# The recommender's attention kernel with its first table rows made on VectorE, shorter idle work, earlier copies, samples in output order and an earlier table load

**Profile.** How to read it: one execution, slowest core, us unless ns; L and a number is a source line. 1 busy time by engine, 2 the same in 40 slices (tenths; PEclk the granted TensorE clock), 3 DMA queues, 4 the chain that set the end, 5 groups by cost and what they waited for, 6 DMA issues and landing times.

```text
span 194.5 us, 4583 instructions
## 1 busy us (share of the span) xinstructions
PE 178.0 (92%) x1900; PEld 84.6 (44%) x1900; DVE 139.8 (72%) x179; ACT 125.7 (65%) x226; POOL 99.6 (51%) x113
## 2 busy tenths in 40 slices
PE   4999849778897999999999999999999999999692
PEld 5999312122332323343434333433435343559660
DVE  4022456664499994969988699979699986979740
ACT  7701455675768696797778796786976687560632
POOL 2477777777777777777777777777000000000000
PEclk9999987999999999999999999999999999999999
DMA  1321111110011141111141111511001300000000
GB/s 18 57 33 30 27 27 27 29 30 24 24 32 27 30 78 32 30 27 27 37 72 27 27 30 27 77 34 28 11 0 17 40 3 0 5 0 3 3 0 0
DMA packets 16565, 5.10 MB, mean 26 GB/s; under 512 B 14548, under 2 KB 14881, under 8 KB 16545
## 3 DMA queue, kind: packets, MB, share of 16 engines
q0 software_dynamic: 3328, 3.41, 7.1%
q1 hardware_dynamic: 12980, 1.40, 5.5%
q10 hardware_dynamic: 237, 0.01, 0.1%
HBM read 3.77 MB, written 0.00 MB: 19 GB/s over the span
## 4 chain that ended last, share of the span: by engine, by line
PE 63%; DVE 6%; ACT 3%; issue 1%; DVEq 0%
PE z_ps L372 32%; PE s_ps L386 17%; PE g_ps L409 5%; PE tr_ps L349 4%; DVE prod L673 1%; PE z_ps L499 1%; ACT hid L551 1%; PE tr_ps L409 1%; PE tr_ps L357 1%; ACT L605 1%; DVE pooled_i L720 1%; PE z_ps L513 1%; DVE pooled L741 1%; DVE pooled_i L735 0%; PE g_ps L504 0%
## 5 line engine op out<-in xcount | busy, mean ns | idle before, releaser
L333 POOL DMA_INDIRECT emb<-in_L_rec_emb_table,rows_all x104 | 98.4, 947 | 36.2 <-issue 31.4
L551 ACT ACTIVATE hid<-z_ps,att_bias 128x872 f32<-128x872 f32 (+1 forms) x96 | 90.3, 989 | 37.8 <-PE z_ps L372 37.4
L673 DVE TENSOR_TENSOR prod<-tr_ps,emb_t 128x2496 f32<-128x2496 f32 x32 | 88.2, 2755 | 31.1 <-ACT emb_t L523 15.6
L372 PE MATMUL z_ps<-prod,att_w 64*64 64x436 f32 (+1 forms) x768 | 84.6, 549 | 8.9 <-DVE prod L675 7.6
L372 PEld LDWEIGHTS z_ps<-prod,att_w 64*64 64x64 f32 x768 | 23.7, 133 | 46.3 <-issue 24.3
L386 PE MATMUL s_ps<-hid,att_d_slide 128*32 128x325 f32 x512 | 41.7, 444 | 0.0
L386 PEld LDWEIGHTS s_ps<-hid,att_d_slide 128*32 128x32 f32 x512 | 13.4, 109 | 31.7 <-issue 19.4
L522 ACT COPY emb_t<-tr_ps 128x208 f32<-128x208 f32 x32 | 10.9, 339 | 14.3 <-PE tr_ps L349 14.3
L349 PEld LDWEIGHTS tr_ps<-ident,emb 128*128 128x128 f32 x64 | 6.6, 141 | 14.3 <-issue 14.2
L349 PE MATMUL tr_ps<-ident,emb 128*128 128x128 f32 x64 | 12.5, 294 | 0.0
L409 PE MATMUL g_ps<-att_diag,emb 128*64 128x104 f32 x192 | 11.2, 258 | 0.0
(11 more groups left out here) (103 smaller groups left out, 91.7 us busy)
## 6 DMA issues: line engine op xcount, KB each, us to landing
emb<-in_L_rec_emb_table,rows_all POOLq DMA_INDIRECT x104, 2.4
att_diag<-att_compact SPq DMA_DIRECT2D x16, 63.4 KB
w_sb<-in_L_rec_w SPq DMA_DIRECT2D x1, 128.0 KB
w_sb<-in_L_rec_w SPq DMA_DIRECT2D x1, 77.0 KB
b_sb<-in_L_rec_b SPq DMA_DIRECT2D x3, 0.5 KB
sx_main<-in_r_sx SPq DMA_DIRECT2D x1, 42.2 KB
att_w<-in_L_rec_att_w_W SPq DMA_DIRECT2D x2, 16.0 KB, 2.1
att_bias<-in_L_rec_att_w_b SPq DMA_DIRECT2D x2, 0.2 KB, 2.3
```

What stands on the lines that cost most here:

```text
L333: nc.gpsimd.indirect_dma_start(emb[:, 2 * v + kk, h, :], None, table.rearrange("f v d -> (f v) d"), bass.IndirectOffsetOnAxis(ap=rows_all[ ...
L372: mm = nc.tensor.matmul(z_ps[kk * A:(kk + 1) * A, 2 * (n % 2) + h, 0:width], att_w2[rows, :], cols[rows, kk, lo:lo + width], start=True, s ...
L551: nc.scalar.activation(hid[:, u % HID_RING, :, lo:lo + width], z_ps[:, 2 * (n % 2):2 * (n % 2) + 2, 0:width], ACT.Relu, bias=att_bias[:, : ...
L673: nc.vector.tensor_tensor(slot[:, :, 0:NFULL].rearrange("p x (s i) -> p x s i", i=F), left, right, ALU.mult).then_inc(prod_ready, 1)
```

**Starting point.**

| what | value |
|---|---|
| median of 3 runs (lowest to highest) | 195.98 us (195.84 to 199.93) |
| the profiled execution | 196.32 us, span 194.5 us |
| busy: TensorE, VectorE, ScalarE, GpSimd | 178.0, 139.8, 125.7, 99.6 us |
| TensorE busy from 50 to 174 us | 122.21 of 124.00 us |
| TensorE busy from 36 to 50 us | 10.16 of 14.00 us |
| granted clock of TensorE: 27 to 30 us, 30 to 33 us, all other stretches | 0.68, 0.76, 1.00 |
| gathers | 104, one every 1.25 us, median 2.4 us from issue to landing |
| idle products: 22 from 9.78 us, 14 from 17.18 us | 7.35 us, 3.29 us |
| turns of units 0 to 6 begin at | 16.96, 22.13, 27.75, 33.44, 39.05, 44.67, 50.28 us |
| last statistics (bn_aggr) | 182.63 us, for 0.26 us |

**Computes.**

```python
B, F, V, D, A, ND = 512, 26, 12500, 64, 64, 13
embeds = emb_table[jnp.arange(F)[None, :], sx]          # (512, 26, 64)
i1, i2 = np.triu_indices(F, k=1)                        # 325 pairs of fields
bi = embeds[:, i1, :] * embeds[:, i2, :]
a = relu(einsum('bpd,da->bpa', bi, att_w_W) + att_w_b)
scores = einsum('bpa,ao->bpo', a, att_d_W) + att_d_b
w = softmax(scores, axis=1)
att_out = sum(w * bi, axis=1)                           # (512, 64)
x = concatenate([att_out, dx], axis=-1)                 # 77 features
mu = mean(x, axis=0); var = mean((x - mu) ** 2, axis=0)
x = (x - mu) * rsqrt(var + EPS) * bn_gamma + bn_beta
x = relu(x @ w1 + b1); x = relu(x @ w2 + b2); x = relu(x @ w3 + b3)
out = sigmoid(x @ wf + bf)
```

**Patch.** The first rows of the fields (field number times 12,500) are no longer brought in by twelve one-row products for the spare slots and two for the main ones. GpSimd writes running numbers on all 104 partitions, VectorE makes the remainder by 26 of each and from it the first row, and one product adds all of them; one second product adds and turns all clipped values. The idle products before the first turn are 20, not 22. In ScalarE's order the copies of place "A" (units 1, 3 and 5) stand before the first relu of their pair of units, not behind it. The samples are laid out so that each half of the cores' columns is a run of 256 samples in output order: values, dense features and probabilities then move in one piece for each half, and both transfers of the spare values are issued by ScalarE, both of the main values by SyncE. The load of the square root's table is asked for behind the last exponentials.

Left out of the diff below: the constants that only check sizes, the declarations of semaphores, and waits whose count follows the number of copies.

```diff
@@ -94,12 +93,13 @@
         dx_rows = sb("dx_rows", [128, 2 * H, FEA])
-        main_i = sb("main_i", [1, C, F], I32)
-        run_i = sb("run_i", [1, EXTRA, F], I32)
-        main_base = sb("main_base", [1, C, Q])
-        run_base = sb("run_base", [1, KM, SPARE])
-        spare_is = sb("spare_is", [1, SPARE, C, Q])
-        ones = sb("ones", [1, H * KM])
+        main_i = sb("main_i", [NG, C, F], I32)
+        run_i = sb("run_i", [NG, C, SPARE], I32)
+        run_quot = sb("run_quot", [NG, C, SPARE], I32)
+        run_rem = sb("run_rem", [NG, C, SPARE])
+        run_wrap = sb("run_wrap", [NG, C, SPARE])
+        first_rows = sb("first_rows", [NG, C, Q])
         zero = sb("zero", [128, 1])
         sx_main = sb("sx_main", [NG, C, F], I32)
         sx_spare = sb("sx_spare", [NG, C, SPARE], I32)
...
@@ -198,7 +197,7 @@
         prob_ready = sem("prob_ready")
         stored = sem("stored")
-        WARM_GATHER, WARM_PROD, WARM_SOFTMAX, WARM_NORM = 22, 14, 12, 18
+        WARM_GATHER, WARM_PROD, WARM_SOFTMAX, WARM_NORM = 20, 14, 12, 18
         N_ATT, N_DENSE = 16 * 7, 16 * 12
...
@@ -235,22 +234,14 @@
             quad, m = slice(Q * c, Q * c + F), 4 * (BLOCKS[b][1] - BLOCKS[b][0])
             copy(att_diag[quad, b % 2, 0:m, c, :], att_compact[quad, 0:m, :]).then_inc(ready, 16)
-        def spare_sx(lo, hi):
-            rows = sx[lo * NG * SPARE // F:hi * NG * SPARE // F, :].rearrange("(c e) f -> c (e f)", c=hi - lo)
+        def main_sx(h):
+            return sx[h * BH:h * BH + MAIN_COLS, :].rearrange("(g c) f -> g c f", c=C)
+        def spare_sx(h):
+            rows = sx[h * BH + MAIN_COLS:(h + 1) * BH, :].rearrange("(c e) f -> c (e f)", c=C)
             return rows.rearrange("c (g q) -> g c q", q=SPARE)
-        def out_main(h):
-            return out[N_EXTRA:B].rearrange("(s a n) -> a s n", s=NS, a=H)[h:h + 1]
-        def out_extra(h):
-            return out[0:N_EXTRA].rearrange("(t a e) -> a t e", a=H, e=EXTRA)[h:h + 1]
-        def prob_main(h):
-            return prob[:, h * BH:h * BH + MAIN_COLS].rearrange("a (s n) -> a s n", s=NS)
-        def prob_extra(h):
-            return prob[:, h * BH + MAIN_COLS:(h + 1) * BH].rearrange("a (t e) -> a t e", e=EXTRA)
         feat_h = feat[:, :].rearrange("p (h n) -> p h n", h=H)
...
@@ -266,8 +257,9 @@
         @block.sync
         def _(sp):
-            sp.dma_start(sx_main[:, :, :], sx[N_EXTRA:B, :].rearrange("(g c) f -> g c f", c=C)).then_inc(main_loaded, 16)
-            sp.dma_start(sx_spare[:, 0:2, :], spare_sx(0, 2)).then_inc(spare_loaded, 16)
+            for h in range(H):
+                g = slice(h * NS * KM, (h + 1) * NS * KM)
+                sp.dma_start(sx_main[g, :, :], main_sx(h)).then_inc(main_loaded, 16)
             for h in range(H):
                 p = h * D
                 sp.dma_start(att_w2[p:p + D, :], att_w).then_inc(att_loaded, 16)
...
@@ -305,17 +297,16 @@
                 for c in range(C):
                     diag_piece(sp.dma_start, b, c, diag_ready)
-            sp.wait_ge(prob_ready, 1)
-            sp.dma_start(out_main(0), prob_main(0)).then_inc(stored, 16)
-            sp.dma_start(out_extra(0), prob_extra(0)).then_inc(stored, 16)
-            sp.wait_ge(prob_ready, 2)
-            sp.dma_start(out_main(1), prob_main(1)).then_inc(stored, 16)
-            sp.wait_ge(stored, 16 * 2 * H)
+            for h in range(H):
+                sp.wait_ge(prob_ready, h + 1)
+                sp.dma_start(out[h * BH:(h + 1) * BH].rearrange("(a n) -> a n", a=1),
+                             prob[:, h * BH:(h + 1) * BH]).then_inc(stored, 16)
+            sp.wait_ge(stored, 16 * H)
         @block.gpsimd
         def _(pool):
+            nc.gpsimd.iota(run_i[:, :, :], pattern=[[0, C], [1, SPARE]], base=0, channel_multiplier=SPARE).then_inc(iota_made, 1)
             nc.gpsimd.iota(main_i[:, :, :], pattern=[[0, C], [V, F]], base=0, channel_multiplier=0).then_inc(iota_made, 1)
-            nc.gpsimd.iota(run_i[:, :, :], pattern=[[0, EXTRA], [V, F]], base=0, channel_multiplier=0).then_inc(iota_made, 1)
             nc.gpsimd.memset(ident[:, :], 0.0).then_inc(consts_made, 1)
             nc.gpsimd.memset(eps_sb[:, :], EPS).then_inc(consts_made, 1)
             pool.wait_ge(consts_made, 2)
...
@@ -325,7 +316,7 @@
             for m, v in enumerate(MAIN_AT):
                 for kk in range(2):
                     for h in range(H):
-                        g = (m // UM * H + h) * KM + 2 * (m % UM) + kk
+                        g = (h * NS + m // UM) * KM + 2 * (m % UM) + kk
                         if (m, kk, h) == (0, 0, 0):
                             pool.wait_ge(rows_ready, 1)
                         elif (m, kk, h) == (UM, 0, 0):
...
@@ -448,22 +439,13 @@
             pe.wait_ge(consts_made, 3)
-            pe.wait_ge(ones_made, 4)
             pe.wait_ge(bases_made, 2)
-            for t in range(NS):
-                g = slice(t * H * KM, (t + 1) * H * KM)
-                rows_ps = rows_bank[t][:, 0:H * KM].rearrange("p (h k) -> p h k", k=KM)
-                nc.tensor.matmul(rows_ps, main_base[:, :, :].rearrange("a c j -> a (c j)"),
-                                 ones[:, :].rearrange("a (h k) -> a h k", k=KM), start=True, stop=False)
-                for q in range(SPARE):
-                    run = run_base[:, :, q:q + 1].rearrange("a k q -> a q k").broadcast_to([1, H, KM])
-                    nc.tensor.matmul(rows_ps, spare_is[:, q, :, :].rearrange("a c j -> a (c j)"), run,
-                                     start=False, stop=False)
-                if t == 0:
-                    pe.wait_ge(main_step, 3)
-                    pe.wait_ge(spare_step, 3)
-                nc.tensor.matmul(rows_bank[t][:, 0:H * KM], sx_clip[:, :, :].rearrange("p c j -> p (c j)"),
-                                 ident[0:NG, g], start=False, stop=True).then_inc(rows_turned, 1)
+            nc.tensor.matmul(tr_ps[1][:, 0:NG], first_rows[:, :, :].rearrange("p c j -> p (c j)"),
+                             ident[0:NG, 0:NG], start=True, stop=False)
+            pe.wait_ge(main_step, 3)
+            pe.wait_ge(spare_step, 3)
+            nc.tensor.matmul(tr_ps[1][:, 0:NG], sx_clip[:, :, :].rearrange("p c j -> p (c j)"),
+                             ident[0:NG, 0:NG], start=False, stop=True).then_inc(rows_turned, 1)
             keep_warm(WARM_GATHER, z_ps[:, 0, :])
             pe.wait_ge(rows_ready, 2)
             turn(0)
...
@@ -569,7 +551,9 @@
                 for v in at(STAGE_AT, p, place):
                     stage(v)
-            act.dma_start(sx_spare[:, 2:C, :], spare_sx(2, C)).then_inc(spare_loaded, 16)
+            for h in range(H):
+                g = slice(h * NS * KM, (h + 1) * NS * KM)
+                act.dma_start(sx_spare[g, :, :], spare_sx(h)).then_inc(spare_loaded, 16)
             nc.scalar.preload_act_table(ACT.Exp)
             act.wait_ge(zero_made, 1)
             for i in range(2):
...
@@ -581,8 +565,9 @@
             act.wait_ge(att_loaded, N_ATT)
             for p in range(NPOS):
                 u = 2 * p
+                at_place(p, "A")
                 relu(u, 0)
-                at_place(p, "A")
                 relu(u, 1)
                 at_place(p, "T")
                 if block_ended(p) is not None:
...
@@ -598,6 +583,7 @@
                 diag_piece(nc.scalar.copy, LAST - 1, c, diag_ready)
             exponentials(LAST)
+            nc.scalar.preload_act_table(ACT.Sqrt)
             act.wait_ge(pooled_done, LAST_Q + 1)
             last_features(nc.scalar.copy, 1)
...
@@ -619,38 +605,40 @@
                 act.wait_ge(logit_done[h], 1)
                 nc.scalar.activation(prob[:, h * BH:(h + 1) * BH], z_ps[0:1, h, 0:BH], ACT.Sigmoid,
                                      bias=bf_sb[:, :], scale=1.0).then_inc(prob_ready, 1)
-            act.wait_ge(prob_ready, H)
-            act.dma_start(out_extra(1), prob_extra(1)).then_inc(stored, 16)
         @block.vector
         def _(dve):
-            nc.vector.memset(spare_is[:, :, :, :], 0.0).then_inc(ones_made, 1)
-            nc.vector.memset(main_base[:, :, :], 0.0).then_inc(ones_made, 1)
-            nc.vector.memset(ones[:, :], 1.0).then_inc(ones_made, 1)
-            dve.wait_ge(ones_made, 3)
-            base = spare_is[:, :, :, :]
-            one_of = bass.AP(base.tensor, base.offset + F, [list(base.ap)[0], [C * Q + 1, SPARE], [Q, C]])
-            nc.vector.memset(one_of, 1.0).then_inc(ones_made, 1)
             nc.vector.memset(zero[:, :], 0.0).then_inc(zero_made, 1)
             nc.vector.memset(att_d_slide[:, :], 0.0).then_inc(zeros_made, 1)
+            dve.wait_ge(iota_made, 1)
+            nc.vector.tensor_scalar(run_quot[:, :, :], run_i[:, :, :], 1.0 / F, 0.5 / F, ALU.mult, ALU.add).then_inc(run_step, 1)
             dve.wait_ge(iota_made, 2)
-            nc.vector.tensor_copy(main_base[:, :, 0:F], main_i[:, :, :]).then_inc(bases_made, 1)
-            nc.vector.tensor_copy(run_base[:, :, :].rearrange("a k q -> a (k q)"),
```

(28 more changed lines are left out.)

**Estimate beforehand.** TensorE was taken to wait for each unit's products up to about 50 us and be nearly always busy afterwards. Start 5.0 + early units 1.5 + table 0.55 + store 0.7 = 7.7 us, so 188.2 us, 8 in 10 between 186.6 and 190.2.

**Effect.** Run time went down by 3.7%.

The changed kernel takes 189.05 us (median of 4 runs, 188.93 to 189.17) against 195.95 us (4 runs), a ratio of 0.963 with a 95% interval of 0.959 to 0.967: faster, by 6.90 us. The forecast was 188.2 us. The profiled execution took 188.93 us, 7.39 us less than the profiled one of before, which lay 0.37 us over its median; the spans differ by 7.36 us (194.48 and 187.12), and that is what the traces can be asked to explain.

The account below looks back on a forecast made before the run.

Parts of the forecast that it names:

- The start: Before the first turn: gathers from about 5.6 us, twenty idle products ending near 11.7, first turn near 12.0 for 16.96; 5.0 us won.
- The copies ahead of the relu: Early units: copies first win about 0.7 us in each of three units, minus the later relu's cost; 1.5 us.
- should be carried to the end: Whole kernel: behind about 50 us TensorE is nearly always busy (122.2 of 124 us), so time won early is kept.
- keep up barely: Early units: gathers land every 5 us and units take at least that, so gathers just keep pace.
- The square root's table: End: the table load ends 0.55 us after the statistics; loaded earlier, it leaves the path; 0.55 us won.
- The last store: End: the last store's issue, SyncE's third at 192.38, becomes its second and begins about 0.7 us earlier.
- The rival: Start: spare values land some 4 us later, gathers start at 9.6, first turn near 16.0, about 193 us; within 2%: 0.08.

**Why the prediction was right, and where two of its terms were not.**

**The start (forecast 5.0 us, measured 4.93).** The reason given held: before the change the first turn waited for 22 idle products that began only at 9.78 us, behind two series of one-row products, and not for its gathers. With 6 idle products instead of 22 and nothing else changed, the kernel before turned its first unit at 13.23 us for 16.96 and took 192.97 us, 3.24 us less. The other 1.20 us of the first turn come with gathers that begin 1.19 us earlier. By the trace that is because VectorE makes the first rows while the values load, so that one product of all 104 columns follows the clipped values at once; it was not run alone. In the changed kernel the gathers set the first turn, at 12.03 us, 0.78 us behind the idle products; with 22 idle products in place of 20 it came at 12.04, and the time was 188.85 us, so the shorter series adds nothing.

**The copies ahead of the relu (forecast 1.5 us, won 1.72 us by unit 5, then mostly given back).** With ScalarE's copies of the turned rows ahead of the relu, each of units 1, 3 and 5 begins its products 0.53 to 0.60 us earlier. The step that failed is that time won early "should be carried to the end" with gathers, four for a unit in 5 us, that "keep up barely". They did up to unit 8, unit 9 waited 0.30 us, and at unit 11 they did not: with a first gather at 5.57 us and one every 1.25 us the rows of unit 11, whose last gather is the 44th, land near 61.9 us, TensorE was ready for them at 60.7, and the lead over the kernel before fell from 6.82 to 5.39 us. The runs show it from two sides. With the copies put back behind the relu the time was 189.69 us, only 0.64 us more (0.13 to 0.45 at the same clock), and the turn of unit 11 did not wait. With the second and third extra unit, which need no gather, moved to places 11 and 17, the lead of 6.81 us lasted to the end and the time was 187.57 us; putting the copies back there cost 2.08 us (189.65), of which about 1.3 to 1.7 at the same clock. The forecast looked at the gathers' pace against the early units alone and did not follow it to the unit where the lead and the order of extra units meet.

**The square root's table (forecast 0.55 us, measured 0.54).** Right: the load ended 0.55 us after the statistics, and asked for earlier it leaves 0.03 us between the statistics and the square root. Without the early load these are 0.57 us again, and the kernel took 189.56 us, 0.51 us more. The Trainium skill, in "ScalarE: Activation LUTs", section "Table sets: the hidden batching unit", says that cheap functions such as relu and copy are in every set; the trace agrees, as the feature copies between the early load and the square root brought no further load, and each load lasted 1.28 us.

**The last store (forecast 0.7 us, measured 1.42).** The size was off because the reason was. The forecast had the last issue begin 0.7 us earlier since SyncE has one store fewer to issue ahead of it. It did begin 0.8 us earlier behind the last sigmoid, but not for the number: four plain stores in the changed kernel took 189.01 us, the same as two, with an end only 0.16 us longer in the trace. It was the shape: pieces of 6 and 104 values made each issue last 0.66 to 0.68 us, and plain runs make it 0.23 to 0.27, the last issue included, which the forecast left as it was. The kernel before with its stores as plain runs, in its own order of samples, took 194.97 us against 196.33, and its end was 1.25 us shorter (1.69 for 2.94). Where the Trainium skill, "DMA: Bandwidth & Descriptors", section "Issuing engines are not separate DMA queues", calls the time to initiate a transfer usually small relative to the transfer, this end is another case: three issues of 0.66 to 0.68 us stood in a row, and the last of them ended 1.52 us behind the last sigmoid, 1.42 before the end of the span.

**The sum.** 4.91 (start) + 1.72 (copies) + 0.18 (two small steps) - 1.43 (gathers) + 0.54 (table) + 1.42 (store) = 7.34 of the 7.36 us between the two spans; between the medians it is 6.90, and 7.7 were forecast. The main cause of the gain is the start: 4.9 us, carried to the end because TensorE is busy nearly without a gap behind unit 7 (with the copies put back the lead of 4.83 us at the first unit is 4.95 at the last). Two errors, 1.43 us too much for the gathers and 0.72 too little for the store, half cancelled; so far the nearness of the total is luck. The rival, late values and a first turn near 16, did not come: the values were clipped at 4.17 us, 0.37 later than before.

**What to carry to other kernels.**

A lead won early lasts only as long as every feed keeps ahead of it: write the landing time of each unit's data beside the time at which it is now wanted, to the last unit, and move units that need no feed to where the two cross (here one line of constants, 1.48 us). Before shortening a wait, look for the second engine that is due right behind it, and before crediting an order of instructions, try it with that second limit out of the way: the same order of two lines was worth 0.64 us or 2.08 between medians, and 0.13 to 0.45 or about 1.3 to 1.7 at the same clock. At the end of a kernel, look at how long the issue of a store lasts; here plain runs of memory were worth 1.25 us and two stores for four 0.16.

**What the runs showed of the hardware.**

The issue of a small store by SyncE lasted 0.23 to 0.27 us for one run of memory and 0.66 to 0.68 for scattered pieces. GpSimd's gathers of 128 rows came every 1.25 us from the second to the last, in each trace: about 0.94 us each and 0.30 between two. They landed 2.4 us after their issue in the median, one of them, in the trace with the early table load left out, after 3.9.

TensorE's granted clock fell in some executions and not in others of the same kernel, in the first units and once in the dense layers, behind a stretch in which the engine had little to do. Behind 2.54 us of idle time it was 0.57 with 6 idle products in the kernel before and 0.60 with the copies put back and the extra units moved, but 1.00 from 20 to 29 us in the profiled execution with the copies put back alone. It is not a matter of that gap alone: with the copies of units 2, 4, 6 and 7 ahead of their relu as well, where the gap was 1.19 us, it also fell, to 0.64 from 23 to 26 us. In the dense layers it was 0.53 to 0.62 from 181 to 185 us with the early table load left out, behind 1.66 us of idle time, and 1.00 in the kernel before behind 1.67. A fall in the first units cost 0.1 to 0.7 us, the one in the dense layers 1.7. What decides whether it falls stays open, and so does what an earlier first gather would bring, which was not tried.
